# Layer 0 attention, layer 0 ffn and layer 1 attention of a four-layer model in one pipeline on different tiles

**Profiler page.** One profiled execution on the slowest core, in us unless ns is written; L12 is line 12 of the kernel. 1 busy time (PEld: TensorE's weight loads), 2 busy tenths in 40 slices (PEclk: granted clock), 3 DMA queues, 4 the chain that ended last, 5 costly groups with the idle time before them and its releaser, 6 DMA issues. The chain is left out here.

```text
span 1223.6 us, 32275 instructions
## 1 busy us (share of the span) xinstructions
PE 1164.5 (95%) x11428; PEld 846.3 (69%) x11428; DVE 819.4 (67%) x2835; ACT 672.1 (55%) x1613; POOL 364.6 (30%) x554
## 2 busy tenths in 40 slices
PE   6789998999999999999899989999897999999998
PEld 5654445565657575757567768887676888879998
DVE  5978896444434343434388888998478999955554
ACT  5656776565655555555444458887344666632221
POOL 3622331121212121212144443332134555411110
PEclk9999998999999999999999999999799999989999
DMA  9000000000000000000000000000000000000000
GB/s 356 23 1 1 1 1 1 1 2 1 1 2 1 1 1 1 1 1 1 1 1 2 1 2 3 3 3 2 2 2 2 3 3 3 2 6 15 19 19 19
DMA packets 10463, 15.67 MB, mean 13 GB/s; under 512 B 577, under 2 KB 8769, under 8 KB 9922
## 3 DMA queue, kind: packets, MB, share of 16 engines
q1 hardware_dynamic: 10306, 13.61, 3.2%
HBM read 11.51 MB, written 2.10 MB: 11 GB/s over the span
## 5 line engine op out<-in xcount | busy, mean ns | idle before, releaser
L160 POOL TENSOR_TENSOR rstd<-var,minus_half 128x1 f32<-128x1 f32 x256 | 144.1, 563 | 303.1 <-DVE var L153 301.4
L803 DVE TENSOR_REDUCE a_rmax<-banks 128x8 f32<-128x512 f32 x64 | 44.3, 692 | 222.7 <-PE banks L878 222.7
L845 POOL TENSOR_TENSOR E<-E,a_rinv 128x512 f32<-128x512 f32 x64 | 66.6, 1063 | 314.7 <-DVE a_rinv L981 314.7
L857 PE MATMUL banks<-context,AT 128*128 128x128 f32 x1024 | 128.9, 285 | 0.6 <-ACT T L926 0.5
L857 PEld LDWEIGHTS banks<-context,AT 128*128 128x128 f32 x1024 | 121.8, 195 | 7.0 <-issue 5.1
L866 PE MATMUL banks<-B,context 128*64 128x512 f32 x512 | 120.1, 605 | 0.0
L926 ACT COPY T<-banks 128x512 f32<-128x512 f32 x128 | 74.8, 586 | 56.4 <-PE banks L857 56.4
L1374 ACT COPY PT<-banks 128x512 f32<-128x512 f32 x128 | 74.5, 582 | 50.8 <-PE banks L1308 50.8
L635 PE MATMUL banks<-WJ,f_xs 128*128 128x512 f32 x192 | 101.1, 614 | 0.6 <-ACT a_E L511 0.6
L944 ACT COPY pack_l_att<-banks 128x512 f32<-128x512 f32 x128 | 74.9, 585 | 40.0 <-PE banks L866 40.0
L168 DVE TENSOR_SCALAR xh<-residual,mv,rstd 128x128 f32<-128x128 f32 x256 | 90.8, 355 | 8.2 <-POOL rstd L160 7.2
(11 more groups left out here) (214 smaller groups left out, 2710.3 us busy)
## 6 DMA issues: line engine op xcount, KB each, us to landing
pack_others<-in_others SPq DMA_DIRECT2D x1, 3485.0 KB, 18.8
residual<-in_x SPq DMA_DIRECT2D x8, 256.0 KB, 6.7
context<-in_ctxT SPq DMA_DIRECT2D x8, 256.0 KB, 6.6
pack_l_att<-in_l_att SPq DMA_DIRECT2D x1, 2048.0 KB, 10.7
out_x<-residual SPq DMA_DIRECT2D x16, 128.0 KB, 1.8
pack_l_ffn<-in_l_ffn SPq DMA_DIRECT2D x1, 1280.0 KB, 7.3
pack_first<-in_first SPq DMA_DIRECT2D x1, 324.0 KB, 2.9
row_biases<-in_row_biases SPq DMA_DIRECT2D x1, 3.0 KB
```

The lines of the kernel that those rows point to most:

```text
L160: self.nc.gpsimd.tensor_tensor(C.rstd[t % 2][:, :], C.var[t % 2][:, :], minus_half[:, :], ALU.pow).then_inc(C.rstd_done, 1)
L857: last = nc.tensor.matmul(psM[j % 2][:, h * P:(h + 1) * P], k["AT"][:, 4 * j + h, :], core.ctx(t), start=True, stop=True)
```

**Old kernel.**

- median of three runs: 1218.28 us
- profiled execution, its time: 1225.35 us
- profiled execution, its span: 1223.6 us
- TensorE (PE) busy: 1164.5 us, 95%
- TensorE weight load (PEld) busy: 846.3 us, 69%
- VectorE (DVE) busy: 819.4 us, 67%
- ScalarE (ACT) busy: 672.1 us, 55%
- GpSimd (POOL) busy: 364.6 us, 30%

**Task.**

```python
for each sublayer:  x = x + tanh(gate) * f(layernorm(x))
# layer 0 attention: one causal head, keys and values from the context
scores = einsum('bqh,bkh->bqk', x @ w_q, ctx @ w_k) / sqrt(128); out = softmax(causal(scores)) @ (ctx @ w_v)
# layer 0 ffn: quantised
act_quant(x):    s = 127 / max(|x|, axis=-1); return clip(round(x * s), -128, 127) / s
weight_quant(w): s = 1 / mean(|w|);           return clip(round(w * s), -1, 1) / s
h = act_quant(x) @ weight_quant(w1).T                  # 128 -> 512
h = depthwise_conv1d(h, conv_w, 3 taps) + conv_b       # along the tokens of a sequence
out = act_quant(silu(h)) @ weight_quant(w2).T          # 512 -> 128
# layer 1 attention: 16 heads of 64, keys and values from the context
q, k, v = x @ Wq, ctx @ Wk, ctx @ Wv; out = softmax(q k^T / 8) v @ Wo
# then layer 1 ffn, layer 2 attention, layer 2 ffn, layer 3 attention, layer 3 ffn
```

**Modification.** The three sublayers become three classes (Attention0 as A, Ffn0 as F, Attention1 as B), and one step of a new function, front, runs all three on different tiles: F starts 6 steps after A, and B 6 steps after F. Layer 1 ffn follows 44 steps after the start. A, F and B have layer norm buffers and semaphores of their own, and parts of one PSUM bank where each had a bank; waits at fixed places of the step order the uses of a shared bank. In F the taps are no longer folded into the weights: three bf16 matmuls multiply the rounded, whole-numbered x (shifted by one token) with the ternary weights into one bank, and after each VectorE multiplies the product by the step of its token and by the tap's weights; GpSimd adds the three and the bias. The steps of the neighbouring tokens come from two matmuls of one column. The old layer functions, shown above, go. Layer 2 ffn multiplies whole tiles where it multiplied per sequence. The diff is cut to its core; of the new classes and of front, the removed lines that stood between are left out.

```diff
     def first(self, pool, i):
         nc, k, wr = self.nc, self.k, self.wr[0][:, :, :].rearrange("p a b -> p (a b)")
-        pool.wait_ge(self.chain, 2 + min(i, 3))
+        pool.wait_ge(self.chain, 2 + min(i, 2))
         if i == 0:
             nc.gpsimd.tensor_scalar(wr, k["l0_w1T"].rearrange("p a b -> p (a b)"), self.small[:, 2:3], 1.0,
                                     ALU.mult, ALU.min).then_inc(self.chain, 1)
         elif i == 1:
             nc.gpsimd.tensor_scalar(wr, wr, -1.0, MAGIC, ALU.max, ALU.add).then_inc(self.chain, 1)
         elif i == 2:
-            nc.gpsimd.tensor_scalar(wr, wr, -MAGIC, self.small[:, 0:1], ALU.add, ALU.mult).then_inc(self.chain, 1)
+            nc.gpsimd.tensor_scalar_add(k["tern1"][:, :], wr, -MAGIC).then_inc(self.tern_done, 1)
         else:
-            j = i - 3
-            nc.gpsimd.tensor_tensor(k["WJ"][:, j, :], wr, k["l0_convw"][:, j, :], ALU.mult).then_inc(self.wj_done, 1)
+            for j in range(3):
+                nc.gpsimd.tensor_scalar_mul(k["l0_convw"][:, j, :], k["l0_convw"][:, j, :], self.small[:, 0:1])\
+                    .then_inc(self.cw_done, 1)
...
+    def transpose_x(self, pe, t):
+        pe.wait_ge(self.xi_done, t + 1)
+        self.nc.tensor.transpose(self.psXI, self.xi[t % 2][:, :], self.k["identb"][:, :]).then_inc(self.n.xtr_done, 1)
+        for j in range(2):
+            last = self.nc.tensor.matmul(self.psBeside[:, j:j + 1], self.k["shift"][:, j, :],
+                                         self.steps[:, t % 4:t % 4 + 1], start=True, stop=True)
+        last.then_inc(self.beside_done, 1)
+    def product(self, pe, t, j):
+        if j == 0:
+            pe.wait_ge(self.n.xT_done, t + 1)
             if t == 0:
+                pe.wait_ge(self.core.filled, FILL_F0)
+                pe.wait_ge(self.quant.tern_done, 1)
+        if 3 * t + j >= 1:
+            pe.wait_ge(self.tap_done, 3 * t + j)
+        self.nc.tensor.matmul(self.psH, self.xs[t % 2][:, j:j + P], self.k["tern1"][:, :], start=True, stop=True)\
+            .then_inc(self.prod_done, 1)
...
+    def tap(self, dve, t, j):
+        p = t % 2
+        dve.wait_ge(self.prod_done, 3 * t + j + 1)
         if j == 0:
+            dve.wait_ge(self.beside_copied, t + 1)
+            if t == 0:
+                dve.wait_ge(self.quant.cw_done, 3)
+            if t >= 2:
+                dve.wait_ge(self.g_done, t - 1)
+                dve.wait_ge(self.th_done, t - 1)
+        elif t >= 1:
+            dve.wait_ge(self.add_done, 3 * t - 2 + j)
+        out = (self.h[p], self.u1, self.u2)[j]
+        step = (self.beside[p][:, 0:1], self.steps[:, t % 4:t % 4 + 1], self.beside[p][:, 1:2])[j]
+        self.nc.vector.scalar_tensor_tensor(out[:, :], self.psH, step, self.k["l0_convw"][:, j, :], ALU.mult, ALU.mult)\
+            .then_inc(self.tap_done, 1)
+    def add(self, pool, t):
+        h = self.h[t % 2][:, :]
+        for j, other in enumerate((self.k["l0_convw"][:, 3, :], self.u1[:, :], self.u2[:, :])):
+            pool.wait_ge(self.tap_done, 3 * t + j + 1)
+            if j >= 1:
+                pool.wait_ge(self.add_done, 3 * t + j)
+            self.nc.gpsimd.tensor_tensor(h, h, other, ALU.add).then_inc(self.add_done, 1)
...
+    def whole_x(self, dve, t):
+        p = t % 2
+        dve.wait_ge(self.round1, 4 * t + 4)
+        if t >= 2:
+            dve.wait_ge(self.n.xtr_done, t - 1)
+        self.nc.vector.tensor_scalar_add(self.xi[p][:, :], self.xq[p][:, :], -MAGIC).then_inc(self.xi_done, 1)
...
+def front(core, k, quant, later):
+    A = Attention0(core, k, 0)
+    F = Ffn0(core, k, quant, A.LAG - 1, A)
+    B = Attention1(core, k, later, F.start + F.LAG - 1, F)
+    SUMS, LATER, SCALE, SPLIT = 3, 8, 18, 20
+    def at(layer, g, lag):
+        t = g - layer.start - lag
+        return t if 0 <= t < NT else None
+    def wait_through(eng, sem, layer, g, lag):
+        n = through(g, layer.start, lag)
+        if n:
+            eng.wait_ge(sem, n)
+    def tensor(pe, g):
+        t4, t5 = at(B, g, 4), at(B, g, 5)
+        f4 = at(F, g, 4)
+        if g == SUMS + 1:
+            quant.total(pe)
+        if t4 is not None:
+            B.project_t(pe, t4, 0)
+        if f4 is not None:
+            F.product(pe, f4, 0)
+        if t4 is not None:
+            B.project_t(pe, t4, 1)
+        wait_through(pe, A.v_copied, A, g - 1, 6)
+        wait_through(pe, F.qT_done, F, g - 1, 6)
+        t = at(A, g, 3)
+        if t is not None:
+            A.S.x_transpose(pe, t, k["ident"], out=A.psXT)
+        t = at(A, g, 4)
+        if t is not None:
+            A.project_q(pe, t)
+        t = at(B, g, 3)
+        if t is not None:
+            B.S.x_transpose(pe, t, k["ident"])
+        t = at(F, g, 3)
+        if t is not None:
+            F.transpose_x(pe, t)
+        if t4 is not None:
+            B.project_t(pe, t4, 2)
+        if f4 is not None:
+            F.product(pe, f4, 1)
+        if t5 is not None:
+            B.transpose_p(pe, t5, 0)
+        if t4 is not None:
+            B.project_t(pe, t4, 3)
+        wait_through(pe, A.q_copied, A, g, 4)
+        wait_through(pe, A.n.xT_done, A, g, 3)
+        wait_through(pe, B.n.xT_done, B, g, 3)
+        wait_through(pe, F.beside_copied, F, g, 3)
+        t = at(A, g, 6)
+        if t is not None:
+            A.transpose_p(pe, t)
+            A.project_v(pe, t)
+        t = at(F, g, 6)
+        if t is not None:
+            F.transpose_q(pe, t)
+        if f4 is not None:
+            F.product(pe, f4, 2)
+        if t5 is not None:
+            B.transpose_p(pe, t5, 1)
+        wait_through(pe, B.n.res_done, B, g - 1, 5)
+        wait_through(pe, F.n.res_done, F, g - 1, 7)
+        wait_through(pe, A.n.res_done, A, g - 1, 7)
+        wait_through(pe, A.exp_done, A, g - 1, 5)
+        t = at(A, g, 5)
+        if t is not None:
+            A.scores(pe, t)
+        t = at(A, g, 7)
+        if t is not None:
+            A.values(pe, t)
+        t = at(F, g, 7)
+        if t is not None:
+            F.down(pe, t)
+        if t4 is not None:
+            for m in range(4):
+                B.project_u(pe, t4, m)
+            B.scores(pe, t4)
+        if t5 is not None:
+            wait_through(pe, A.exp_done, A, g, 5)
+            wait_through(pe, A.n.res_done, A, g, 7)
+            wait_through(pe, F.n.res_done, F, g, 7)
+            B.values(pe, t5)
+        if LATER <= g < LATER + later.GROUPS:
+            later.multiply(pe, g - LATER)
+    def scalar(act, g):
+        t4, t5 = at(B, g, 4), at(B, g, 5)
+        if t4 is not None:
+            B.copy_t(act, t4, 0)
+            B.copy_t(act, t4, 1)
+        wait_through(act, A.n.xtr_done, A, g, 3)
+        wait_through(act, A.q_done, A, g, 4)
+        wait_through(act, B.n.xtr_done, B, g, 3)
+        wait_through(act, F.beside_done, F, g, 3)
+        t = at(A, g, 3)
+        if t is not None:
+            A.copy_x(act, t)
+        t = at(A, g, 4)
+        if t is not None:
+            A.copy_q(act, t)
+        t = at(B, g, 3)
+        if t is not None:
+            B.copy_x(act, t)
+        t = at(F, g, 3)
+        if t is not None:
+            F.copy_x(act, t)
+        if t4 is not None:
+            B.copy_t(act, t4, 2)
+        if t5 is not None:
+            B.copy_p(act, t5, 0)
+        if t4 is not None:
+            B.copy_t(act, t4, 3)
+        wait_through(act, A.ptr_done, A, g, 6)
+        wait_through(act, A.v_done, A, g, 6)
+        wait_through(act, F.qtr_done, F, g, 6)
+        t = at(A, g, 6)
+        if t is not None:
+            A.copy_pv(act, t)
+        t = at(F, g, 6)
+        if t is not None:
+            F.copy_q(act, t)
+        if t5 is not None:
+            B.copy_p(act, t5, 1)
+        t = at(A, g, 5)
+        if t is not None:
+            A.exponent(act, t)
+        if t4 is not None:
+            B.copy_u(act, t4, 0)
+        t = at(F, g, 4)
+        if t is not None:
+            F.tanh(act, t)
+        if t4 is not None:
+            for m in range(1, 4):
+                B.copy_u(act, t4, m)
+        t = at(F, g, 5)
+        if t is not None:
+            F.quantise(act, t)
+        if LATER <= g < LATER + later.GROUPS:
+            later.copy(act, g - LATER)
+        if t4 is not None:
             for hf in range(2):
+                B.exponent(act, t4, hf)
+    def vector(dve, g):
+        f4 = at(F, g, 4)
+        if g == 4:
+            dve.wait_ge(core.tanhed, 1)
+        if f4 is not None:
+            F.tap(dve, f4, 0)
+        t = at(F, g, 5)
+        if t is not None:
+            F.silu_and_step(dve, t)
+        if f4 is not None:
+            F.tap(dve, f4, 1)
+            F.tap(dve, f4, 2)
+        wait_through(dve, A.s_done, A, g, 5)
+        wait_through(dve, A.n.o_done, A, g, 7)
+        wait_through(dve, F.n.o_done, F, g, 7)
+        t = at(A, g, 7)
+        if t is not None:
+            A.residual(dve, t)
+        t = at(F, g, 7)
+        if t is not None:
+            F.residual(dve, t)
+        t = at(A, g, 5)
```

(203 more changed lines are left out.)

877 lines of the change are left out of this document (306 added, 571 removed).

**After the run.** The kernel now needs 3.3% less time.

The kernel after takes 1178.56 us (median of four runs, 1177.97 to 1179.19), against 1218.68 us before: 40.1 us less, a ratio of 0.9669 (95% interval 0.9652 to 0.9685). The direction was forecast; the 14 us forecast are about a third of what came.

What follows compares the result with a forecast made beforehand. TensorE was taken to bound the kernel before only in layer 1 attention, and the merged full step. Fill 91, full steps 373, then 85 and 37 us make 586 us; with the remaining 623 unchanged, predicted 1204 us, range 1172 to 1245.

Steps and rivals of the forecast that it cites:

- what bounds the merged step: Full step of all three layers: TensorE holds at least 15.4 us, 12.31 layer 1 attention plus 3.1 layer 0; VectorE 12.4 us.
- the 0.379 they were priced at: Three bf16 products in layer 0 ffn: at most 379 ns each on TensorE by the bias row, so 36 us.
- The fill: 16 steps before the full ones: about 7 us loading, ten steps of about 3 us, six of about 9; estimated 91 us.
- a full step of 16.2 us, 15.4 of work and 0.8 of waits: Steps running all three layers: 15.4 us TensorE work plus 0.8 us waits for the shared bank and ScalarE's copies.
- The 23 full steps: Steps in which all three layers run: 373 us together.
- the next six steps: Six steps without layer 0 attention after the full ones: estimated at 14.1 us each, 85 us together.
- the last three: Three steps of layer 1 attention alone: 37 us together.
- that TensorE bounds the kernel before only in layer 1 attention: Kernel before, first three stages: TensorE bounds only the last, busy 391 of 392 us; layer 0's stages take 201 us before it.
- The fear behind the 0.8 us: Full step: products share one bank with the taps and ScalarE's copies stand behind layer 0's exponent, adding 0.8 us of waits.
- that the rest stays as it is: After layer 1 attention: the remaining 623 us unchanged; layer 2 ffn's rewritten matmuls have as many columns as before.
- The other side: Order on four engines costs 2.5 us, not 0.8, in each of 23 full steps: 1243 us; chance of slower 0.39.

**Why the direction was right and the size wrong.**

The main cause of the 40 us: layer 0 attention and layer 0 ffn, which took the first 207 us by themselves, now run beside layer 1 attention, with products that cost TensorE 0.21 us each where an fp32 product costs 0.86 to 0.92. Layer 1 attention starts at 92.7 us instead of 207.5, 115 us earlier. Its 32 steps then take 467.4 us instead of 392.5, 75 us longer, since a step that holds all three layers costs 15.19 us instead of the 12.31 us of layer 1 attention alone. So its last scores end at 560.1 us instead of 600.0, 39.9 us earlier. Behind that point the two traces differ by 6.8 us, about as much as the profiled execution of the kernel before lies above its median; 4.8 us of them are layer 2 ffn, and how much of that the medians keep is open.

**Right: what bounds the merged step.** The prediction said that TensorE bounds the full step, with 15.4 us of work. From one start of the scores to the next it has 15.19 us with one gap of 0.15, so 15.04 us. Layer 1 attention takes 12.02 us of them in its new order, measured with the stages one after another, instead of 12.31. That leaves 3.0 us a tile for layer 0, and 3.1 were forecast, in part by luck: the three products took 0.21 us each and not the 0.379 they were priced at, 0.5 us less, and two products of one column that the sum did not list took 0.42 us.

**Right: the fill.** Forecast at 91 us to the first projection of layer 1 attention, from 7 us of loading, ten short steps and six of about 9 us in which VectorE and its waits set the pace; measured 92.7 us, with 8.4 to 9.3 us between the taps of successive tiles.

**Wrong: a full step of 16.2 us, 15.4 of work and 0.8 of waits.** This is the step that failed. The 23 full steps were forecast at 373 us and took 347.0, 15.09 us on average, and these 26 us are the whole miss between the forecast 14 us and the measured 40. Most of it is the waits: forecast at 0.8 us, a guess for the taps that share a bank with the products and for ScalarE's copies behind layer 0's exponent, measured at 0.15, which the copies cost; 23 x 0.65 = 15 us. Another 23 x 0.36 = 8 us is the work, 15.04 us and not 15.4. The rest are the shorter steps at the ends of the 23. The other terms cancel: the fill 92.7 us for 91, the next six steps 79.7 for 85, the last three 40.6 for 37.

**Wrong, though the sum did not rest on it: that TensorE bounds the kernel before only in layer 1 attention.** In the middle of layer 0 ffn it had no room either. The row is a window of the kernel before, with the busy time of TensorE, its weight load, VectorE, ScalarE and GpSimd:

```profile
165.00:180.00 15.00, 15.00 (x71) 6.69 (x70) 14.38 (x63) 10.35 (x20) 5.05 (x14) 1.00 0.01 1
```

TensorE was busy for all of the 15 us and VectorE for 14.4 of them. So overlap alone, with that much work left on TensorE, had little to give, and the cheaper products had to come with it.

**The fear behind the 0.8 us was nevertheless sound.** The chain over VectorE is a second bound just below TensorE's. With two of eight head pairs left out of the values of layer 1 attention, 0.48 us of TensorE in every step, the step fell by only 0.2, from 15.19 to 14.99 us, and the third product began to wait for the second tap (1175.9 us). With the row maximum between the first two taps taken over 128 of 512 values, 0.4 us of VectorE, the step stayed at 15.19 us (1176.5 us). With both taken it fell to 14.74 us (1166.1 us). So in the change TensorE decides by 0.2 us, and with anything more in the chain VectorE decides: one more 128x512 instruction there brought the step to 16.67 us and the kernel to 1232.5 us, 1 per cent slower than before the change (ratio 1.0105, 1.0068 to 1.0142). The loop runs from the maximum of the scores over the tile's sums, the first tap, the silu and the second tap to the third product and back to the scores.

**Wrong: that the rest stays as it is.** The prediction saw as many columns in layer 2 ffn and expected nothing. Its step fell from 1.77 to 1.62 us, 4.8 us in 32 tiles. Four half-width matmuls became two whole-width ones there, and the operand of the two matmuls behind them lost its gaps. The first of these two took 0.33 us before and 0.22 after, which is 0.11 of the 0.15 us; the second, whose operand lost its gaps as well, took 0.22 us both times, so the gaps alone are not the cause. Whether it is the change of width just before the first one, no run separates.

**What neither half does alone.** With the three products in fp32 and the overlap kept, the full step is 17.17 us and the kernel takes 1234.8 us, 1 per cent slower than before (ratio 1.0123, 1.0065 to 1.0181): TensorE has no room for fp32 products. With the narrow products kept and the stages one after another it takes 1426.6 us (one run), since layer 0 ffn in its new form takes 8.0 us a tile by itself, against 4.2 before, and layer 0 attention 4.45 against about 2.1. In this order the three taps and the additions that the narrow products need are affordable only beside layer 1 attention's TensorE work. This staged run uses step orders made for the merged pipeline, so it shows what the new layers cost here and is no best staged kernel; the narrow products in the old order were not run.

**The other side.** The strongest way to a slower kernel was 2.5 us of waits in each full step, 1243 us. The change stays clear of it by little: with one more VectorE instruction among the taps a step took 1.5 us more.

**What to carry to other kernels.**

When stages with different limits are merged, add up each engine's work for the step, and then trace the longest loop that passes from engine to engine and back to the same point in the next step: both are bounds, and busy shares show only the first. An engine that is busy for 12.3 of 15.2 us may have no room at all where the loop runs through it; here one instruction in the wrong place cost 54 us. If a cut on one engine brings less than its size, look at what the bounding engine begins to wait for, and try the two cuts together before giving either up.

**What the hardware showed that was not expected.**

A VectorE instruction with both tensors in SBUF and GpSimd's additions hold each other up, and the one that starts first goes through. The silu product of 128x512 takes 0.68 us with the stages one after another, where it starts ahead of GpSimd's addition (251.07 and 251.24 us in one step) and the addition is drawn out to 1.64 us. It takes 0.97 us on average in full steps of the change, and 1.76 us with one more such instruction in front of it; GpSimd's addition beside it takes 1.72 us, against 1.28 us for the additions that follow the taps. The taps themselves, which read one operand from PSUM, take 0.74 to 0.75 us in all of these runs. One tensor in SBUF can be enough to be held up: with the stages one after another, the normalisation of 128x128 that falls beside an addition took 1.25 us, and 0.34 in the change, where it does not.

The Trainium skill, in "SBUF: two separate sides" of the page "SBUF — State Buffer", says that a VectorE instruction with two SBUF inputs and a GpSimd instruction that reads SBUF exclude each other for a whole instruction, whichever starts first. The trace agrees in the order: in one step of the change GpSimd's division ends at 277.56 + 2.04 = 279.60 us, the silu product, recorded from 279.07, ends 0.55 us later at 280.15, and the addition, recorded from 279.56, ends 1.14 us after that, at 281.29 us.

A product of 128x512 led the next matmul by 0.21 to 0.22 us in bf16 and by 0.86 to 0.92 us in fp32. The Trainium skill, in "TensorE Precision Notes" of "FP8 and Floating Point Precision", counts four passes for true fp32, and the ratio of about four agrees.
